# Fourteen score maxima in the scan block, and half 1 of the first batch's softplus inside the loop of scans

**Profile.** One profiled execution on the slowest core, in us unless ns is written; L12 is line 12 of the kernel. 1 busy time (PEld: TensorE's weight loads), 2 busy tenths in 40 slices (PEclk: granted clock), 3 DMA queues, 4 the chain that ended last, 5 costly groups with the idle time before them and its releaser, 6 DMA issues. The chain is left out here.

```text
span 1831.4 us, 20720 instructions
## 1 busy us (share of the span) xinstructions
PE 1674.2 (91%) x7760; PEld 731.5 (40%) x7760; DVE 1420.0 (78%) x2052; ACT 1045.4 (57%) x1317; POOL 509.0 (28%) x290
## 2 busy tenths in 40 slices
PE   5888888998877779899999999999999799999997
PEld 3343443443333322233333333333332356666665
DVE  2779999888899688788888888888885146666655
ACT  3777678778655316566666666666667532222221
POOL 3556777967888652000000000000000000000000
PEclk9899999999999868899999999999999899999999
DMA  2000000100110223311111101111000000000000
GB/s 72 1 1 1 0 1 0 47 0 1 38 35 1 81 40 97 74 27 27 27 28 27 27 27 27 26 26 23 8 2 2 1 1 1 12 7 6 7 6 12
DMA packets 32364, 38.64 MB, mean 21 GB/s; under 512 B 7040, under 2 KB 19592, under 8 KB 32264
## 3 DMA queue, kind: packets, MB, share of 16 engines
q1 hardware_dynamic: 32264, 37.31, 9.0%
HBM read 26.94 MB, written 9.96 MB: 20 GB/s over the span
## 5 line engine op out<-in xcount | busy, mean ns | idle before, releaser
L1305 DVE TENSOR_REDUCE mpiece<-banks 128x1 f32<-128x512 f32 x1024 | 640.2, 683 | 96.2 <-PE banks L1143 93.2
L1271 ACT ACTIVATE probs<-psS 128x1024 f32<-128x1024 f32 x512 | 496.3, 1021 | 243.9 <-PE psS L1159 243.5
L460 POOL TENSOR_TENSOR state<-state,cbc 128x1024 f32<-128x1024 f32 x128 | 316.7, 2483 | 131.1 <-DVE state L877 112.5
L877 DVE TENSOR_TENSOR_SCAN state<-dA,psB 128x1024 f32<-128x1024 f32 x128 | 292.5, 2285 | 6.6 <-issue 2.9
L1169 PE MATMUL banks<-probs,vq 128*32 128x512 f32 x2048 | 274.5, 607 | 0.0
L1143 PE MATMUL banks<-k_stack,q_stack 96*128 96x512 bf16 x768 | 266.5, 387 | 4.3 <-DVE mpiece L1305 4.1
L567 PE MATMUL psY<-state,ident 128*128 128x512 f32 x512 | 254.6, 621 | 14.0 <-POOL state L460 9.9
L1159 PE MATMUL psS<-q_stack,k_stack 128*128 128x512 bf16 x768 | 228.8, 381 | 7.2 <-DMA q_stack<-m_parts 6.5
L1670 ACT ACTIVATE gate<-psA 128x512 f32<-128x512 f32 x128 | 76.3, 597 | 235.8 <-PE psU L1601 235.8
L1085 POOL COPY vq<-v_all 128x256 f32<-128x256 f32 x16 | 6.3, 400 | 647.3 <-PE banks L1169 647.3
L1743 DVE TENSOR_TENSOR hT<-gate,psU 128x512 f32<-128x512 f32 x128 | 87.6, 687 | 110.2 <-ACT gate L1670 109.6
(11 more groups left out here) (227 smaller groups left out, 1680.1 us busy)
## 6 DMA issues: line engine op xcount, KB each, us to landing
q_stack<-scratch SPq DMA_DIRECT2D x108, 64.0 KB
k_stack<-scratch SPq DMA_DIRECT2D x108, 64.0 KB
scratch<-parts SPq DMA_DIRECT2D x36, 128.0 KB
early<-scratch SPq DMA_DIRECT2D x72, 64.0 KB
out<-xs SPq DMA_DIRECT2D x8, 256.0 KB, 2.3
scratch_v<-conv_w SPq DMA_DIRECT2D x6, 256.0 KB, 2.0
v_all<-scratch_v SPq DMA_DIRECT2D x3, 512.0 KB, 4.1
scratch<-attn SPq DMA_DIRECT2D x4, 256.0 KB
```

The source lines that it names most:

```text
L460: nc.gpsimd.tensor_tensor(state[:, j % STATES, :], state[:, j % STATES, :], cbc[:, j % CSLOTS, :], ALU.mult).then_inc(hc_ready, 1)
L877: nc.vector.tensor_tensor_scan(state[:, j % STATES, :], dA[:, j % SLOTS, :], psB[:, j % 2, :], 0.0, ALU.mult, ALU.add).then_inc(scans, 1)
L1271: nc.scalar.activation(probs[:, u % 2, pair, :], psS[:, pair, :], ACT.Exp, scale=SCALE).then_inc(exp_done, 1)
L1305: nc.vector.reduce_max(mpiece[:, i % 2, n:n + 1], next_slot(), AX).then_inc(slot_emptied, 1)
```

**Timings so far.**

| what | before |
|---|---|
| median of 3 runs | 1835.78 us (1832.39 to 1837.68) |
| the profiled execution | 1833.22 us |
| its span | 1831.4 us |
| TensorE busy | 1674.2 us (91%) |
| VectorE busy | 1420.0 us (78%) |
| ScalarE busy | 1045.4 us (57%) |
| GpSimd busy | 509.0 us (28%) |

**Reference program.**

```python
xx, res = split(x @ in_w.T); xx = silu(conv(xx) + conv_b)
delta, B, C = split(xx @ xproj_w.T)
delta = softplus(delta @ dt_w.T + dt_b)
# for each time l, channel d, state n
state = exp(delta * A) * state + delta * B * xx
y = sum_n(state * C) + xx * D
x = x + layernorm((y * silu(res)) @ out_w.T)
...
scores = q @ k.T * scale
probs = softmax(scores)        # the largest score of a row is taken off first
```

**Patch.** Three things. Fourteen of attention's 64 first maxima are made at the end of the scan block, in psB, around the last sum into psY and the last out products, and kept in early_max; the norms and products of attention move to other places among the 50 that stay. For batch 0, half 1 of the gate, the delta products, the softplus, its sum and its product with xx move into the loop; half 0's product with xx goes from GpSimd to VectorE, and half 0's gate to step 15 ahead of the loop. For the other batches rows and the delta of half 0 stand one step later, and some steps of the stack, the softplus and a norm move with them.

```diff
--- before.py
+++ after.py
@@ -39,6 +39,7 @@
 STACKED = 16 * 2 * PAIRS
+EARLY_MAX = 14
...
+        early_max = sb("early_max", [P, EARLY_MAX])
...
@@ -207,6 +209,8 @@
         bB_done = sem("a_bB_done")
         bC_done = sem("a_bC_done")
         cbc_ready = sem("a_cbc_ready")
+        max_filled = sem("a_max_filled")
+        max_emptied = sem("a_max_emptied")
         dA_ready = sem("a_dA_ready")
         dBu_ready = sem("a_dBu_ready")
         scans = sem("a_scans")
@@ -257,8 +261,8 @@
             8: (("gate", 0, 0), ("gate", 0, 1)),
             9: (("conv", 1, 0),), 10: (("conv", 1, 1),), 11: (("conv", 1, 2),), 12: (("conv", 1, 3),),
             13: (("gate", 1, 0), ("gate", 1, 1)),
-            16: (("rows", 0),), 17: (("rows", 1),),
-            19: (("delta", 0, 0),), 20: (("delta", 0, 1),),
+            17: (("rows", 0),), 18: (("rows", 1),),
+            20: (("delta", 0, 0),), 21: (("delta", 0, 1),),
             22: (("delta", 1, 0),), 23: (("delta", 1, 1),),
             25: (("rturn", 0),), 26: (("rturn", 1),),
             27: (("q", 0),), 28: (("q", 1),),
@@ -272,26 +276,29 @@
             26: (("k", 0),), 27: (("k", 1),),
             28: (("v", 0), ("v", 1)),
         }
+        GATES_0 = ((-1, 15), (0, 0))
+        DELTA_0, SOFT_0, ADDED_0, DU_0 = (0, 1), 3, 5, 6
         OF_BEFORE = ("out", "rturn", "q", "k", "v")
 
         def table(b):
 
             return LAST_PRODUCTS if b == B - 1 else PRODUCTS
 
-        TURN, ROWS, EARLY = 1, 17, 4
+        TURN, ROWS, EARLY = 1, 18, 4
         OUT, RTURN, KS = (4, 4), (26, 23), (30, 27)
         TAPPED = HB // 2
         FIRST = [psC[:, 0], psC[:, 1], psB[:, 0, 0:HB], psB[:, 0, HB:L]]
         STEPS, LAG = NH2 * NS, 2
-
-        SILU_AT, SOFT_AT = 14, (21, 24)
+        BEFORE_Y = 6
+
+        SILU_AT, SOFT_AT = 14, (22, 24)
         ADD_1, GATE_1, ADD_0, GATE_0 = 1, 2, 18, 21
-        SPLIT, DU_AT = (18, 19, 20), (25, 28)
+        SPLIT, DU_AT = (20, 21, 22), (25, 28)
 
 
         NORM_X = (3, 4, 6)
         NORM_Y = ((7, 8, 10), (7, 8, 10))
-        NORM_F = ((14, 15, 17), (13, 14, 16))
+        NORM_F = ((13, 15, 18), (13, 14, 16))
         NORM_R = ((20, 20, 23), (18, 18, 20))
         SUBTRACT = ({29: (0, 0), 30: (0, 1), 0: (1, 2), 1: (1, 3)}, {26: 0, 27: 1, 28: 2, 29: 3})
         MIDDLE = ({30: (0, 0), 31: (0, 1), 1: (1, 2), 2: (1, 3)}, {27: 0, 28: 1, 29: 2, 30: 3})
@@ -313,12 +320,15 @@
 
         def products(s, b, before, after):
 
-            if b == 0 and s == 0:
-                for at in itertools.product(range(NH2), range(NB)):
-                    yield "gate", 0, at
+            if (b, s) in GATES_0:
+                for c in range(NB):
+                    yield "gate", 0, (GATES_0.index((b, s)), c)
+            if (b, s) == DELTA_0:
+                for c in range(NB):
+                    yield "delta", 0, (1, c)
             for what, *at in table(b).get(s, ()):
                 of_before = what in OF_BEFORE
-                if before if of_before else after:
+                if (before if of_before else after) and not (b == -1 and (what, at[0]) == ("delta", 1)):
                     if not (what == "gate" and b == -1):
                         yield what, b - 1 if of_before else b + 1, at
 
@@ -405,12 +415,14 @@
                         nc.gpsimd.tensor_tensor(xn[:], cen[:], bc(rstd, QT), ALU.mult).then_inc(xn_ready, 1)
                         pool.wait_ge(xn_ready, later + 1)
                         pool.sem_inc(norm_ended, 1)
-                    if after and s in DU_AT:
+                    if b == 0 and s == DU_0:
+                        pool.wait_ge(delta_ready, NH2)
+                        nc.gpsimd.tensor_tensor(du[0][:, 1, :], delta[0][:, 1, :], xx[:, 0, 1, :], ALU.mult).then_inc(du_ready, 1)
+                    if after and nxt and s in DU_AT:
                         h = DU_AT.index(s)
                         d = delta[nxt % 2][:, h, :]
-                        if nxt:
-                            pool.wait_ge(soft_ready, nxt * NH2 + h + 1)
-                            nc.gpsimd.tensor_tensor(d, d, soft[:, h, :], ALU.add).then_inc(delta_ready, 1)
+                        pool.wait_ge(soft_ready, nxt * NH2 + h + 1)
+                        nc.gpsimd.tensor_tensor(d, d, soft[:, h, :], ALU.add).then_inc(delta_ready, 1)
                         pool.wait_ge(delta_ready, nxt * NH2 + h + 1)
                         nc.gpsimd.tensor_tensor(du[nxt % 2][:, h, :], delta[nxt % 2][:, h, :], xx[:, nxt % 2, h, :], ALU.mult).then_inc(du_ready, 1)
                     if before and s == of(NORM_Y, b)[2]:
@@ -585,11 +597,35 @@
                             sum_states(j - LAG)
                         for product_s in products(step, b, b >= 1, b + 1 < B):
                             product(*product_s)
-                for j in range(B * STEPS - LAG, B * STEPS):
-                    sum_states(j)
+                qs, ks = early_stacks(early)
+
+                def maximum(n):
+
+                    h, q, c = n // (QT * NB), n // NB % QT, n % NB
+                    if n < 2 * NB:
+                        pe.wait_ge(scans, B * STEPS - 1 + n // NB)
+                    else:
+                        pe.wait_ge(max_emptied, n - 2 * NB + 1)
+                    nc.tensor.matmul(psB[:, n // NB % 2, half(n % NB)], qs[0:KM, h, q * P:(q + 1) * P], ks[0:KM, h, half(c)],
+                                     start=True, stop=True).then_inc(max_filled, 1)
+
+                pe.wait_ge(stack_in, STACKED)
+                for n in range(NB):
+                    maximum(n)
+                sum_states(B * STEPS - 2)
+                for n in range(NB, BEFORE_Y):
+                    maximum(n)
+                sum_states(B * STEPS - 1)
+                for n in range(BEFORE_Y, BEFORE_Y + 2 * NB):
+                    maximum(n)
+                n = BEFORE_Y + 2 * NB
                 for s in range(OUT[0] + 1):
                     for product_s in products(s, B, True, False):
                         product(*product_s)
+                        for n in range(n, n + NB):
+                            maximum(n)
+                        n += 1
+                assert n == EARLY_MAX
 
             @block.scalar
             def _(act):
@@ -650,6 +686,12 @@
                     last.then_inc(bank_used, 1)
                     emptied += 1
 
+                def soft_made(h):
+
+                    act.wait_ge(bank_used, emptied)
+                    ch.chain(nc.scalar.activation(soft[:, h, :], soft[:, h, :], ACT.Exp, scale=-1.0))
+                    nc.scalar.activation(soft[:, h, :], soft[:, h, :], ACT.Ln, bias=1.0).then_inc(soft_ready, 1)
+
                 def functions(s, b):
 
                     if b == 0 and s == SILU_AT:
@@ -665,11 +707,10 @@
                             for owner in ((0, 1) if b == 1 else (b,)):
                                 nc.scalar.activation(sres[:, owner % 2, h, :], sres[:, owner % 2, h, :], ACT.Silu).then_inc(gate_ready, 1)
                         nc.scalar.preload_act_table_set("natural_log_exp_and_others")
-                    if s in SOFT_AT:
-                        h = SOFT_AT.index(s)
-                        act.wait_ge(bank_used, emptied)
-                        ch.chain(nc.scalar.activation(soft[:, h, :], soft[:, h, :], ACT.Exp, scale=-1.0))
-                        nc.scalar.activation(soft[:, h, :], soft[:, h, :], ACT.Ln, bias=1.0).then_inc(soft_ready, 1)
+                    if b == 1 and s == SOFT_0:
+                        soft_made(1)
+                    if s in SOFT_AT and (b or s == SOFT_AT[0]):
+                        soft_made(SOFT_AT.index(s))
 
                 squares = 0
 
@@ -859,9 +900,14 @@
                 between_scans(-2, False, False)
                 constants()
                 between_scans(-1, False, True)
-                for h in range(NH2):
+                def add_soft(h):
+
                     dve.wait_ge(soft_ready, h + 1)
                     nc.vector.tensor_tensor(delta[0][:, h, :], delta[0][:, h, :], soft[:, h, :], ALU.add).then_inc(delta_ready, 1)
+
+                add_soft(0)
+                dve.wait_ge(delta_ready, 1)
+                nc.vector.tensor_tensor(du[0][:, 0, :], delta[0][:, 0, :], xx[:, 0, 0, :], ALU.mult).then_inc(du_ready, 1)
                 for b in range(B):
                     for step in range(STEPS):
                         h, j = step // NS, b * STEPS + step
@@ -877,11 +923,21 @@
                         nc.vector.tensor_tensor_scan(state[:, j % STATES, :], dA[:, j % SLOTS, :], psB[:, j % 2, :],
                                                      0.0, ALU.mult, ALU.add).then_inc(scans, 1)
                         behind_scan(step, b, b >= 1, b + 1 < B)
+                        if j == ADDED_0:
+                            add_soft(1)
+                def maxima(lo, hi):
+
+                    for n in range(lo, hi):
+                        dve.wait_ge(max_filled, n + 1)
```

(44 more changed lines are left out.)

**After the run.** Change in run time: -0.72%.

The changed kernel took 1822.22 us (median of 4 runs, 1821.57 to 1824.3), the kernel before, run beside it, 1836.05 us: a ratio of 0.9928, 95% interval 0.9913 to 0.9943. That is 13.8 us less by the medians. The profiled spans differ by 11.1 us (1831.4 and 1820.3), and the following goes by them.

A forecast was written before the change was run, and what follows sets the result against it. VectorE was taken to set the pace in the scan loop and at the start of attention. 1835.8 us less 1.5 (loop start), 1.5 (later rows) and 5.8 (maxima) gave about 1827 us, range 1819 to 1835.

The forecast's parts named there:

- Start of the loop: Entry to the scan loop: first scan starts 3.1 us earlier, of which 1 to 2 us net remain.
- Rows one step later: Scan loop, three batches: a step more of room eases VectorE's 5.39 us wait for psB, giving 1 to 2 us.
- Maxima: Scan block's end and attention's start: 14 fewer maxima save 8.5 us, less 2 (longer block), less 0.7 (norms): 5.8.

**Why the prediction was right about the gain and wrong about where it comes from.**

The prediction gave 1827 us, range 1819 to 1835, and faster; the measured 1822.22 us lies inside. It summed three terms, and only one of them is in the measured times.

The main cause of the outcome is the fourteen row maxima, which left the stretch of attention that VectorE bounds and went into two gaps at the end of the scan block. With the maxima and attention's new places alone the kernel took 1823.8 us beside 1835.59 (0.9929), all of the change's gain. With the fourteen left out of the changed kernel altogether it took 1824.14 us, no less: where they stand now they cost 0.2 us.

- **Start of the loop: the mechanism was right, the net gain not measured.** It was said that the first scan would start 3.1 us earlier, that the wait of 3.76 us behind the gates would hardly shrink, and that 1 to 2 us would be left. The first scan starts 3.1 us earlier, measured from the split of the stack of rows into bf16 parts ahead of the loop, and the wait is now 1.75 and 2.00. But later waits for psB and the sum of half 1 took 2.9 us back by step 10, where 1.9 had been allowed. With this part alone the kernel took 1836.53 us beside 1835.59 (1.0002, 0.9993 to 1.0012): no gain that can be measured, though one of up to 1.3 us lies within the interval.
- **Rows one step later: the step that failed.** It was said that the wait of 5.39 us for psB would ease and give back 1 to 2 us over three batches. The wait eased, to 3.56 us, and one of 2.15 us ahead of the next batch's split went away. But two costs stood in no term of the sum: a new wait of 1.81 us behind the second rows product, and 2.18 us of a collision. The split moved too, so its cast to bf16 came behind the gate of half 0, which let GpSimd's product start first. The cast went from 0.66 to 2.84 us in each of three batches. This part alone measured 0.9993 (0.9981 to 1.0005). With only the gate of the changed kernel moved from step 21 to 23, which puts the cast directly behind a scan, the cast took 0.66 us, the loop 548.03 us instead of 556.68, and the kernel 1812.94 us instead of 1822.22. About 3.9 us of that stand around the cast; the rest came from the last batch, where the gate itself had waited for GpSimd in the kernel before as well, and from a stretch of the loop, at the change to the second batch, in which TensorE was granted a clock of 1.00 instead of a mean of 0.90.
- **Maxima: right in kind, mis-sized.** The term was 5.8 us: 8.5 of fewer maxima, less 2 for a longer block and 0.7. It measured 10.6, 10.79 in attention less 0.20 at the block's end. The block did not grow by 2 us, because the wait of 6.8 us for the stores of the last parts holds it open about as long. The forecast's own figures put the end of the eight maxima behind the gate at 625.5 us, ahead of 626.79, where attention started before, so nothing stood behind the 2 us. And attention lost nothing: beside the 14 maxima of 0.605 us (8.5) its idle time fell by 1.32 us, and one small cast to bf16 took 0.86 us where it had taken 2.10. In both kernels that cast ended about 0.1 us behind a product of GpSimd; it had started 0.09 us after the product before, and 1.34 us after it now. No run gave attention its new places without the maxima, so how the 10.79 us divide rests on these durations.

The sum came out near by luck, because the terms missed in opposite directions: 3 us of loop that isn't there, and 4.8 us of maxima too few.

The Trainium skill, in "SBUF — State Buffer", section "Who interferes with whom", states that VectorE and GpSimd share a pair of SBUF ports, that a cast can hold that pair for its whole length and block the other engine, and that an instruction of VectorE with two SBUF inputs contends with one of GpSimd that reads SBUF. The same section of the Trainium skill states that the issue order decides which of the two waits. By that rule the first to start keeps its length and the next carries the wait. The traces agree: with the order gate, GpSimd's product, cast they took 1.20, 3.19 and 2.84 us, and with the cast ahead of the product 0.66 and 2.66, where undisturbed they take 1.20, 2.36 and 0.66.

**What to carry to other kernels.**

Before work is put into an idle gap, ask what ends the gap: here the wait for a store held the block open through 7.7 idle us, and eight reductions behind the gate were all but free. They filled the gap: VectorE was then the last engine to finish, so a ninth may not be free. When instructions move to other steps, check each new neighbour on VectorE against what GpSimd does at that moment; a two-step move of one gate was worth 9.3 us, two thirds of the 13.8 of the whole change. One such meeting is left in every kernel here: the gate behind step 2 of the last batch takes 4.04 us before and 4.00 after, where others take 1.20. And read each stretch by itself: two parts that sum to nothing look, in the total, as if they had never been there.

**What was not expected of the hardware.**

A wait of VectorE or GpSimd for the other shows as a longer instruction and not as idle time: the cast 0.66 or 2.84 us, the gate 1.20, 2.11 or 4.04, GpSimd's product 2.36, 2.66 or 3.19, each with the same shapes. A maximum of the rows with themselves in the cast's place took 1.22 us alone and 3.38 beside GpSimd. The scan and the product into psB, which have one input in SBUF and one in PSUM, kept their length beside GpSimd in all eight traces, 2.27 to 2.29 and 1.21 to 1.23 us.

The loop's length goes with TensorE's granted clock. At the change from the first batch to the second, four scans with their products took 17.28 us in the changed kernel, at a mean of 0.90 of the full clock, and 15.50 with half 1's move alone, at 1.00, with the same instructions on VectorE. In the first, TensorE had just been idle for 2 us and then ran at the lower of its two levels (0.50, 1.2 GHz). This was seen and not tested: no run changed the clock alone.
